# A graph layer and routed attention: the last batch's transposes move from the DMA to TensorE, and weights are scaled one at a time

### What is the reference?

```python
xn = layernorm(x)
alpha = softmax(relu((xn@wq) @ (xn@wk).T) * (adj != 0), axis=1)
x = x + alpha @ (xn @ weight)                      # graph layer
xn2 = layernorm(x)
gate = sigmoid(xn2 @ Wg); idx = top_k(gate, half of the tokens)
q, k, v = (xn2[idx] @ W for W in (Wq, Wk, Wv))     # 16 heads of width 32
attn = softmax(q @ k.T / sqrt(32))
out = x;  out[idx] += ((attn @ v) @ Wo) * gate[idx]
```

### What was edited?

Period 33 (`final`) no longer rounds and DMA-transposes the exponentials and the attention output of batch 31: TensorE transposes the fp32 tiles into PSUM, ScalarE and VectorE split them there, and the attention products go group by group of heads. The projection of batch 30 moves from period 32 (`draining`) to period 33, that of batch 29 is stored in period 32 after the roundings of xn2. In period 31 (`closing`) the messages come ahead of the values, and the residual and its statistics for batch 31 are done there between the maxima of the scores. Weights 3 to 6 get a scale each instead of two in one step; weight 2 is rounded and rested in two steps, weight 3's rest goes to GpSimd in period 0. ScalarE computes one exponential while the weights are loaded. In period 0 the statistics and the normalisation of the next x come ahead of the masking. GpSimd adds the row index before it waits for the gated rows.

The diff, cut to its core:

```diff
-        WGROUPS = [(0, 2), (2, 3), (3, 5), (5, NW)]
+        WGROUPS = [(0, 2)] + [(i, i + 1) for i in range(2, NW)]
...
 GpSimd
-            weight_low(2)
...
-                    pool.wait_ge(gated_ready, t - 3 + 1)
-                    pool.wait_ge(out_stored[buf], before * 16 + 16)
+                    pool.wait_ge(picked_id_ready, t - 3 + 1)
                     pool.tensor_tensor(picked_row[buf][:, :], picked_id[buf][:, :], first_row[:, :], ALU.add)\
                         .then_inc(picked_row_ready, 1)
                     pool.drain()
+                    pool.wait_ge(out_stored[buf], before * 16 + 16)
+                    pool.wait_ge(gated_ready, t - 3 + 1)
+                    pool.tensor_tensor(first_row[:, :], first_row[:, :], batch_rows[:, :], ALU.add)\
+                        .then_inc(picked_row_ready, 1)
                     pool.indirect_dma_start(out_rows, bass.IndirectOffsetOnAxis(
...
+                if first(t):
+                    pool.wait_ge(alpha_lo_ready, TC)
+                    weight_low(3)
...
 ScalarE
+            act.wait_ge(consts_zeroed, 7)
+            act.activation(first_exp[:, :], eps[:, 0:1], ACT.Exp)
             act.wait_ge(w_fold_ready, 1)
...
-            scale_weight(2, 1)
-            scaled_weight_high(2)
+            weight_high(2, 1)
...
+                if draining(t):
+                    gated_projection(h, 3)
...
+                if second(t):
+                    scale_weight(4, 3)
                 if gnn and not first(t):
                     high(y[0][:, 0, :], ps_y[0][:, :], y_psum, g * TC + 1, y_hi_ready)
...
                 if first(t):
                     xn_high()
+                    scale_weight(3, 2)
...
                 if first(t):
+                    scaled_weight_high(3)
                     high(y[0][:, 0, :], ps_y[0][:, :], y_psum, g * TC + 1, y_hi_ready)
...
+                if final(t):
+                    for i in (2, 3):
+                        act.wait_ge(et_psum, i + 1)
+                        act.activation(e_t[0][:, i, :, :].rearrange("p k n -> p (k n)"), ps_et[i][:, :], ACT.Copy)\
+                            .then_inc(et_hi_by_act, 1)
+                    gated_projection(h, 3, ps_proj_drain)
...
+                if final(t):
+                    act.wait_ge(ot_psum, 1)
+                    act.activation(o_t[0][:, :, :].rearrange("p k n -> p (k n)"), ps_ot[:, :], ACT.Copy)\
+                        .then_inc(ot_hi_ready, 1)
+                elif tail:
                     act.activation(o_s[0][:, :], o_norm[:, :, :].rearrange("p h d -> p (h d)"), ACT.Copy)\
                         .then_inc(o_hi_ready, 1)
                 if attn:
                     exponentials(a, 0)
                     exponentials(a, 1)
-                    e_high(a, 0)
+                    if not draining(t):
+                        e_high(a, 0)
                     exponentials(a, 2)
-                    e_high(a, 1)
-                if tail:
+                    if not draining(t):
+                        e_high(a, 1)
+                if tail and not closing(t) and not draining(t):
                     gated_projection()
...
 VectorE
-            weight_maximum(3)
+            weight_low(2)
...
+                if attn and not draining(t):
+                    residual(a, buf_a, half_a)
+                    residual_statistics(a, buf_a)
                 if second(t):
                     weight_maximum(5)
+                    weight_tops(3)
...
+                if draining(t):
+                    values_split(f)
...
-                    if second(t):
-                        weight_low(3)
...
-                    if second(t):
-                        weight_maximum(6)
...
+                if second(t):
+                    weight_scales(4)
+                    weight_maximum(6)
...
+                if final(t):
+                    for i in range(GROUPS):
+                        if i < 2:
+                            dve.wait_ge(et_psum, i + 1)
+                            dve.tensor_copy(e_t[0][:, i, :, :].rearrange("p k n -> p (k n)"), ps_et[i][:, :])\
+                                .then_inc(et_hi_ready, 1)
+                        low(e_t[1][:, i, :, :].rearrange("p k n -> p (k n)"), ps_et[i][:, :],
+                            e_t[0][:, i, :, :].rearrange("p k n -> p (k n)"),
+                            et_hi_ready if i < 2 else et_hi_by_act, i % 2 + 1, et_lo_ready)
+                    exponential_sums()
...
+                        if closing(t) and i == 2:
+                            residual(g, buf_g, half)
...
+                    if closing(t):
+                        residual_statistics(g, buf_g)
...
 TensorE
+                    xqk(1).then_inc(xqk_psum, 1)
                     if second(t):
-                        weight_bounds(2)
-                    xqk(1).then_inc(xqk_psum, 1)
+                        weight_bounds(3)
...
                     if second(t):
-                        pe.wait_ge(w_max_ready, 2 * KC + 5)
-                        weight_rows(3)
-                        pe.wait_ge(w_lo_ready, 1)
+                        pe.wait_ge(w_low_by_pool, 1)
                     picked_product(3, ps_q, q_psum)
                     if second(t):
-                        weight_bounds(3)
+                        weight_bounds(4)
                         pe.wait_ge(w_low_by_pool, 2)
                     picked_product(4, ps_k, k_psum)
...
+                def transpose_exponentials(i):
+                    pe.wait_ge(e_ready, f * GROUPS + i + 1)
+                    for j in range(KC):
+                        last = pe.transpose(ps_et[i][:, j * P:j * P + P], e[:, i, j, :], ident[:, :])
+                    last.then_inc(et_psum, 1)
+
+                def attend_group(i):
+                    pe.wait_ge(et_lo_ready, i + 1)
+                    attend(range(i, 8, GROUPS), 0)
+                    return attend(range(8 + i, HEADS, GROUPS), 1)
...
+                if final(t):
+                    transpose_exponentials(0)
+                    transpose_exponentials(1)
+                    project(h, ps_proj_drain)
+                    pe.wait_ge(v_lo_ready, f + 1)
+                    attend_group(0)
+                    transpose_exponentials(2)
+                    attend_group(1)
+                    transpose_exponentials(3)
+                    attend_group(2)
+                    attend_group(3).then_inc(o_psum, 2)
...
+                if tail and not draining(t):
+                    if final(t):
+                        pe.wait_ge(o_sum_ready, f * 2 + 2)
+                        for i in range(2):
+                            pe.wait_ge(o_norm_ready, f * 2 + i + 1)
+                            for k in (2 * i, 2 * i + 1):
+                                last = pe.transpose(ps_ot[:, k * P:k * P + P],
...
+                        pe.wait_ge(ot_hi_ready, 1)
...
+                    else:
+                        project(f, ps_proj)
```

More of the change, by code:

```diff
@@ L294, in third, with closing, draining, final @@
             return isinstance(t, int) and t == 2
+        def closing(t):
+            return isinstance(t, int) and t == BATCHES - 1
+        def draining(t):
+            return isinstance(t, int) and t == BATCHES
+        def final(t):
+            return isinstance(t, int) and t == BATCHES + 1
         def reused(before):
@@ L442, in period @@
                     weight_low(4)
-                if tail:
+                if tail and not final(t):
                     for i in range(1, GROUPS):
@@ L582, in period @@
                 if second(t):
-                    weight_high(5, 3)
+                    weight_high(5, 4)
                 if third(t):
-                    weight_high(6, 3)
+                    weight_high(6, 5)
                 if attn:
                     high(k_t[0][:, :, :].rearrange("p k n -> p (k n)"), ps_k[:, :], k_psum, a + 1, k_hi_ready)
[L588 to L593, removed]
+                if final(t):
[4 more added lines that the diff above has]
+                    gated_projection(h, 3, ps_proj_drain)
+                if tail and not closing(t):
+                    attention_cross()
                 if gnn:
                     high(y[0][:, 1, :], ps_y[1][:, :], y_psum, g * TC + 2, y_hi_ready)
+                if closing(t):
+                    attention_cross()
                 if tail:
                     act.wait_ge(o_norm_ready, f * 2 + 2)
+                if final(t):
[3 more added lines that the diff above has]
+                elif tail:
                     act.activation(o_s[0][:, :], o_norm[:, :, :].rearrange("p h d -> p (h d)"), ACT.Copy)\
@@ L771, in period @@
                                                  accum_out=z[:, c:c + 1]).then_inc(z_ready, 1)
+                if draining(t):
+                    values_split(f)
+                if second(t):
+                    weight_scales(3)
+                    dve.scalar_tensor_tensor(out=unscale[:, 4:5], in0=w_pow[:, 3:4],
```

(96 more changed lines are left out.)

136 lines of the change are left out of this document (76 added, 60 removed).

### What does the profiler show before the change?

The page is one execution under the profiler, slowest core; times in us unless marked ns, Lnnn a source line. Parts: engine busy times, 40 slices in busy tenths (PEclk is TensorE's granted clock), DMA queues, the critical chain, the costliest instruction groups (busy, mean ns, idle before and its releaser), DMA issues. The chain is left out here.

```text
span 1023.7 us, 27885 instructions
## 1 busy us (share of the span) xinstructions
PE 967.1 (94%) x10612; PEld 685.8 (67%) x10612; DVE 810.0 (79%) x2100; ACT 606.7 (59%) x1804; POOL 440.5 (43%) x528
## 2 busy tenths in 40 slices
PE   7879999999999999999999999999999999999762
PEld 3556667677766777777667767776667677776441
DVE  6689888878888888888888888888888888887730
ACT  2256666556667665566666655666666555666640
POOL 1323544444454444444544444444434445444332
PEclk9999999999999999999999999999999999999975
DMA  8315655665555545655555456555554465555423
GB/s 290 120 43 104 111 122 112 96 125 118 123 121 120 116 104 103 133 116 124 120 119 121 110 93 131 121 124 117 119 123 113 96 119 123 123 113 98 75 47 52
DMA packets 274244, 116.65 MB, mean 114 GB/s; under 512 B 241824, under 2 KB 250016, under 8 KB 274208
## 3 DMA queue, kind: packets, MB, share of 16 engines
q1 hardware_dynamic: 269024, 106.75, 46.7%
q0 software_dynamic: 4608, 8.39, 6.5%
q10 hardware_dynamic: 576, 1.05, 0.3%
HBM read 32.77 MB, written 25.17 MB: 57 GB/s over the span
## 5 line engine op out<-in xcount | busy, mean ns | idle before, releaser
L515 ACT ACTIVATE e<-bank,s_bias,unscale 128x128 f32<-128x128 f32 x512 | 229.3, 483 | 41.6 <-DVE s_bias L906 41.6
L418 POOL TENSOR_TENSOR e_s_lo<-e,e_s_hi 128x512 f16<-128x512 f32 x128 | 145.9, 1167 | 234.7 <-ACT e_s_hi L522 136.1
L452 POOL TENSOR_TENSOR xn_s_lo<-xn,xn_s_hi 128x512 f16<-128x512 f32 x62 | 72.5, 1190 | 152.9 <-DVE alpha_lo L623 151.6
L475 ACT ACTIVATE y_hi<-bank 128x512 f16<-128x512 f32 x64 | 38.2, 597 | 135.2 <-PE bank L928 135.1
L515 ACT ACTIVATION_READ_ACCUMULATOR e<-bank,s_bias,unscale 128x1 f32 x512 | 118.2, 231 | 0.0
L928 PE MATMUL bank<-sel_t_hi,w_hi 128*128 128x128 f16 x1024 | 100.7, 222 | 0.8 <-DVE sel_t_lo L807 0.8
L928 PE MATMUL bank<-sel_t_lo,w_hi 128*128 128x128 f16 x1024 | 100.8, 222 | 0.0
L928 PE MATMUL bank<-sel_t_hi,w_lo 128*128 128x128 f16 x1024 | 100.6, 221 | 0.0
L574 ACT ACTIVATE al_exp<-al_relu,al_bias,unscale 128x256 f32<-128x256 f32 x64 | 37.9, 592 | 103.3 <-DVE al_bias L849 103.3
L621 DVE TENSOR_TENSOR y_lo<-bank,y_hi 128x512 f16<-128x512 f32 x64 | 44.2, 691 | 62.1 <-ACT y_hi L475 61.4
L902 DVE TENSOR_REDUCE s_max<-bank 128x4 f32<-128x512 f32 x128 | 87.3, 682 | 0.4 <-PE bank L1121 0.4
(11 more groups left out here) (149 smaller groups left out, 2410.7 us busy)
## 6 DMA issues: line engine op xcount, KB each, us to landing
x_in<-in_x SPq DMA_DIRECT2D x32, 512.0 KB, 4.9
out<-x_mid SPq DMA_DIRECT2D x32, 512.0 KB, 3.1
adj_in<-in_adj_t SPq DMA_DIRECT2D x32, 256.0 KB, 2.9
e_t_hi<-e_s_hi SPq DMA_TRANSPOSE x128
e_t_lo<-e_s_lo SPq DMA_TRANSPOSE x128
w_raw<-in_gnn_wk_t ACTq DMA_DIRECT2D x4, 256.0 KB, 4.5
w_raw<-in_gnn_wq_t SPq DMA_DIRECT2D x4, 256.0 KB, 5.2
w_raw<-in_gnn_w SPq DMA_DIRECT2D x1, 1024.0 KB, 10.4
```

Of the source, the lines that this page charges most:

```text
L418: pool.tensor_tensor(e_s[1][:, i, :], e[:, i, :, :].rearrange("p k n -> p (k n)"), e_s[0][:, i, :], ALU.subtract).then_inc(e_lo_ready, 1)
L452: pool.tensor_tensor(xn_s[1][:, c, :], xn[:, c, :], xn_s[0][:, c, :], ALU.subtract)\
L475: act.activation(dst, src, ACT.Copy, scale=scale).then_inc(done, 1)
L515: last = act.activation(e[:, i, j, :], ps_scores[i][:, j * P:j * P + P], ACT.Exp, bias=s_bias[:, h:h + 1], scale=unscale_scores, accum_out ...
```

### How fast was the old version?

| | |
|---|---|
| time, median of 3 runs (lowest, highest) | 1023.79 us (1022.58, 1024.88) |
| the profiled execution: its own time, its span | 1025.48 us, 1023.7 us |
| TensorE busy, share of the span | 967.1 us, 94% |
| VectorE, ScalarE, GpSimd busy | 810.0, 606.7, 440.5 us |
| mean granted TensorE clock | 0.978 of full speed |
| TensorE busy in 130 to 160 us (middle) | 30.00 of 30 us |
| TensorE busy in 20 to 40, 40 to 60, 60 to 80, 80 to 100 us | 16.78, 14.34, 14.34, 18.88 of 20 us |
| TensorE busy in 960 to 975, 975 to 990 us | 8.37, 11.90 of 15 us |
| TensorE busy in 990 to 1005, 1005 to 1024 us; granted clock there | 4.04 of 15, 5.39 of 19 us; 0.61, 0.59 |

### What did the forecast say?

TensorE was taken to bound the kernel's middle, with gains only where it waits: 11 us at the end, 0.5 closing order, 3 beginning, so 1023.8 - 14.5 = 1009.3 us. Predicted 1009.5 us, range 1004.5 to 1015.5.

### Faster or slower?

Faster: a run takes 1.4% less time than it did.

The kernel takes **1009.42 us** (median of 4 runs, 1008.08 to 1012.72) where the kernel before took 1024.34 us beside it (4 runs, 1022.58 to 1026.01): a ratio of **0.9859**, 95% interval 0.9828 to 0.9891. The profiled execution took 1008.32 us.

The account below looks back on a forecast made before the run.

Parts of the forecast that it names:

- The end term of 11 us: End of the kernel: last attention products 8 us earlier, second turn 2 us cheaper, row index about 1 us; together 11 us.
- The last exponential ends earlier: Last batch: without the gated-row copy and rounding passes on ScalarE, the last exponential comes at about 991.5 us, not 995.4.
- The attention products: Last batch: with TensorE transposing after its projection of batch 30, the products end near 997.5 instead of 1005.4 us: 8 us.
- The second turn: Before the last projection: 6.12 us of TensorE idle time becomes sum, norm, transpose and copy, about 4 us: 2 us gained.
- The projection at the low clock: Last projection, at the end: 1.87 us for four products at the low clock, said to stay.
- The row index, computed early: At the end: takes about 1 us off the step from the gated copy to the indirect DMA.
- The term of 3 us for the first periods: First two periods: the weight maximum and VectorE's subtraction leave the query product's path; after remaining waits, 3 us gained.
- the waits that I could see: First periods: key product waits for GpSimd's 4.06 us subtraction, batch 0's messages about 0.7 us longer, a bounds product waits.
- The messages of the first batch: First periods: the messages of batch 0 wait about 0.7 us longer.
- the bounds product amid the first products of period 1: Period 1: a bounds product now waits amid the first products; no size of its own given.
- The reordered closing periods: Closing periods near the end: perhaps 0.5 us gained, since VectorE does the same work.
- The feared way to 1028 us: Waits hold TensorE 4 us in the head, closing copies queue on VectorE, the end gains nothing: about 1028 us; slower 0.03.

### Why was the prediction right or wrong?

The prediction was 1009.5 us, from three terms: 11 us at the end, 0.5 us from the closing order, 3 us in the first periods. The time is 1009.42 us. The sum fits, but two of its terms are wrong in opposite directions: the end was put too small and the beginning too large. That the total came out so close is luck.

**The main cause is the last period: the last batch's exponentials and attention output are turned by TensorE and not by DMA, and the projection of batch 30 has moved out of the last exponentials' way.** With the last period alone put back to its old form, and all else of the change kept, the kernel took 1022.46 us against 1024.37 before (0.9989, 0.997 to 1.0008). So that part carries 13.0 us of the 14.9; between pairs of profiled executions the last period is 14.4 to 14.6 us shorter. The end term of 11 us was too small by 2 to 3.6 us. Step by step, counted from the first exponential of the last batch:

- The last exponential ends earlier because the copy of the gated rows and the rounding passes leave ScalarE's list: predicted 3.9 us, measured 3.8. Right. With the copy alone put back among the exponentials they ended 2.25 us later, and the end of the program came 3.9 us later (one run).
- The attention products were put 8 us earlier. They are 10.7 us earlier: they end 2.96 us after the last exponential, where they ended 9.9 us after it. This is the step that was mis-sized, by 2.7 us. I had the projection of batch 30 come first and end at 993, as its old 4.37 us at the low clock would have it, and the four groups of heads follow it. That misread the change: the diff puts two groups of transposes ahead of the projection. They ran in what had been idle time, TensorE stayed at 2.4 GHz (granted clock 1.00, before 0.61), and the 12 products took 2.59 us. With the projection put ahead of the transposes they took 4.05 us, after 2.46 us of idle time (one run). And the groups overlapped: when the last exponential ended, two of the four groups had been turned and split. With the first turn alone back on the DMA the kernel took 1021.51 us; part of that is GpSimd's order, as it issued the scatter of batch 30 ahead of the last rests.
- The second turn was put 2 us cheaper; it is 3.0 us cheaper (6.12 us to 3.1). With that turn alone back on the DMA the kernel took 1012.53 us, 3.1 us more. The miss is in the same direction: the steps on idle engines are 0.6 to 0.8 us each.
- The projection at the low clock was said to stay. Most of it did, but TensorE now comes to it from 0.75 us of idle time and not from 6.12, and the first four products took 1.23 us to the start of the next, the following four 1.70: a part still ran at full clock, and 12 products take 4.45 us at a granted clock of 0.62 instead of 4.96 us at 0.54. That is 0.5 us that I had not counted.
- The row index, computed early, was put at 1 us; from the gated copy to the indirect DMA is 1.49 us where it was 1.88: 0.4 us.

The steps add up (10.7 + 3.0 + 0.5 + 0.4 = 14.6 us, with the last exponential's 3.8 inside the 10.7), but the parts of the change do not: with single parts put back, the way from the last batch's gate cast (VectorE's cast of the gate values) to the last indirect DMA grew by 10.5 us (first turn), 4.2 (second turn) and 3.9 (the copy), 18.6 in all, against 14.4 for the whole. A part that is put back into the new order also holds up what now stands around it: with the copy back, for one, the final projection ran wholly at 1.2 GHz (5.3 us against 4.45).

**The term of 3 us for the first periods was wrong.** Two things were right: the 4.45 us wait for the weight maxima went, and the query product came 6.2 us earlier. The step that failed is that I let 3 us of this lead reach the middle of the kernel, after subtracting the waits that I could see. It was given back in some 20 us: TensorE waited 1.25 us ahead of the scores, 2.92 us for the diagonal of the last weight, and the value product after that wait took 4.88 us at half clock instead of 2.59. The messages behind them started 0.8 us earlier than before, and that is less than the 1.5 us that this execution had already led by at the gate cast of period 1. What fits this is that VectorE, not TensorE, fills the 24 us from 60 to 84 us: 20.65 us busy before, 21.25 after. A run in which the last weight's maximum was moved out of the way, so that the value product ran at full clock and the messages started 5.35 us earlier (1.1 us of it from an earlier start), took 1010.75 us: no gain. VectorE came to the residual behind those messages at 82.80 us (82.56 in the kernel after), and TensorE waited for VectorE again. No run with less work on VectorE was made, so that less of it would let the lead through is not shown. The messages of the first batch, which I had put 0.7 us later, were 0.67 us earlier; the bounds product amid the first products of period 1 did wait, 2.37 us.

**The reordered closing periods** were put at 0.5 us. Between period 31 and the first exponential of the last batch the lead grows from 1.8 to 2.8 us in the two profiled executions: about the right size, but with the last period alone put back the first periods and the closing order together are worth 1.1 us with an interval (0.8 us slower to 3.1 us faster) that holds zero. The two were not told apart.

The feared way to 1028 us, new waits in the first periods and closing copies that queue on VectorE, came true in its first half only: the waits ate the gain of the first periods, and did not reach beyond it.

### What carries over to other kernels?

In a drain, where the engines are idle, price a turn as a chain: from the last attention product to the projection, sum and norm included, it was 6.1 to 6.5 us with rounding, rest, issue and landing of the DMA for one 128x512 tile, and 3.1 us over TensorE. Put work that is already waiting (here transposes) ahead of a product that matters, so that TensorE does not come to it from an idle gap. In a stretch that another engine fills, a wait taken from TensorE returns a few instructions later; look at the busy share of that engine in that stretch before counting the wait as gain.

### What was not expected of the hardware?

**Transposes kept TensorE at full clock.** Two groups of four fp32 transposes (0.66 us each group, with 1.10 us of idle time ahead of the second) stood ahead of the 12 products that ran at a granted clock of 1.00; without them, after 2.46 us of idle time, the first eight ran at 0.53. In the four traces with the transposes ahead the 12 products took 2.59 us each time; in the four without, behind 2.44 to 2.46 us of idle time, 4.05 to 4.37 us. At the very end one group did not keep it: four transposes (0.68 us) stood between 1.69 and 0.75 us of idle time ahead of the final projection, and it fell to 1.2 GHz within its first products (granted clock 0.71 from 995.05 to 996.28, then 0.50). From one group of four 128x512 products to the next it took 0.87 us at full clock (986.00 to 986.87) and 1.70 us in the final projection (996.28 to 997.98): 217 and 425 ns for one product. The Trainium skill, "TensorE: Matmul & The Clock Gate", section "Wait — 56ns, not 53.3ns?", states 215.7 ns and 426.7 ns for back-to-back products of this width at the two levels. The trace agrees.

**The same start scatters.** Up to the gate cast of period 1 the kernel after and its six variants have the same program, yet in their profiled executions that cast stands between 53.6 and 56.6 us; the first 16 products take 8.58 to 10.13 us while the weights land. A gain of less than 3 us in the first periods can't be read from two traces.

**Two rests beside a subtraction.** GpSimd took 4.32 us for two 128x512 rests while VectorE's 128x2048 subtraction took 2.87 us in the same stretch; elsewhere two such rests take 2.27 us and that subtraction 2.34. The rests took 4.31 to 4.42 us beside such a subtraction in all eight traces, the kernel before included. The subtraction was slow (2.86 to 2.87 us) in six of them only: it took 2.43 us in the kernel before and 2.34 with the last weight's maximum moved. What slows either was not tested by itself.
